# DIN attention on one core: order of layer 1, layer 2 and the masks within a slot

**Profile.** How to read it: one execution, slowest core, us unless ns; L and a number is a source line. 1 busy time by engine, 2 the same in 40 slices (tenths; PEclk the granted TensorE clock), 3 DMA queues, 4 the chain that set the end, 5 groups by cost and what they waited for, 6 DMA issues and landing times.

```text
span 340.0 us, 24187 instructions
## 1 busy us (share of the span) xinstructions
PE 325.0 (96%) x10280; PEld 219.0 (64%) x10280; DVE 308.9 (91%) x1475; ACT 257.2 (76%) x523; POOL 178.8 (53%) x204
## 2 busy tenths in 40 slices
PE   4889998999999999999999999999999999999994
PEld 3546575667676677666767667676667666676552
DVE  5779797999999999999999999999999999999781
ACT  1358687888888888888888888888888888888511
POOL 0505365456655566555665666655566555564420
PEclk9999999999999999999999999999999999999995
DMA  6652445455555545665556555555455654455000
GB/s 198 226 142 90 162 144 195 149 159 184 194 198 175 165 168 185 197 191 150 165 186 199 175 153 172 188 195 186 150 170 178 196 187 168 159 176 190 3 4 1
DMA packets 20672, 55.02 MB, mean 162 GB/s; under 512 B 10516, under 2 KB 12180, under 8 KB 20636
## 3 DMA queue, kind: packets, MB, share of 16 engines
q1 hardware_dynamic: 19784, 54.16, 48.4%
q10 hardware_dynamic: 852, 0.47, 0.6%
HBM read 54.01 MB, written 0.60 MB: 161 GB/s over the span
## 4 chain that ended last, share of the span: by engine, by line
PE 91%; DVE 3%; ACT 2%; DMA 1%; issue 1%; SPq 0%; DVEq 0%; ACTq 0%
PE x L729 25%; PE x L754 20%; PE x L781 13%; PE sc L796 12%; PE x L722 7%; PE sc L790 6%; PE x L772 3%; DVE M L452 1%; PE x L822 1%; DMA w<-in_params 1%; ACT G L380 1%; PE sc L694 1%; PE x L698 1%; DVE H L592 1%; DMA cb<-C3a 0%
## 5 line engine op out<-in xcount | busy, mean ns | idle before, releaser
L673 POOL TENSOR_TENSOR Hm<-H,M 128x800 f32<-128x800 f32 x64 | 110.7, 1730 | 132.1 <-issue 103.1
L605 DVE CUSTOM_DVE_ANT_0 junk<-sc,X 128x200 f32<-128x200 f32 x512 | 151.6, 362 | 11.2 <-PE sc L796 4.5
L380 ACT ACTIVATE G<-x 128x800 f32<-128x800 f32 x128 | 107.2, 837 | 31.0 <-PE x L729 26.6
L729 PE MATMUL x<-X,W 64*32 64x200 f32 x4000 | 120.0, 334 | 0.6 <-issue 0.4
L754 PE MATMUL x<-X,W 64*32 64x200 f32 x2048 | 98.2, 348 | 0.9 <-DVE H L592 0.6
L354 ACT ACTIVATE W<-Wc,big 128x192 f32<-128x192 f32 x256 | 94.9, 445 | 5.4 <-POOL Wc L640 5.4
L729 PEld LDWEIGHTS x<-X,W 64*32 64x32 f32 x4000 | 91.3, 137 | 2.3 <-issue 1.5
L754 PEld LDWEIGHTS x<-X,W 64*32 64x32 f32 x2048 | 55.7, 142 | 42.8 <-issue 39.8
L592 DVE SCALAR_TENSOR_TENSOR H<-x,ratio,G 128x400 f32<-128x400 f32 x128 | 75.2, 629 | 6.2 <-ACT G L390 5.4
L390 ACT ACTIVATE G<-x 128x400 f32<-128x400 f32 x128 | 57.5, 502 | 25.9 <-PE x L781 25.9
L452 DVE TENSOR_SCALAR M<-iota,lens_at 128x200 bf16<-128x200 bf16 x256 | 71.3, 340 | 0.0
(11 more groups left out here) (106 smaller groups left out, 92.2 us busy)
## 6 DMA issues: line engine op xcount, KB each, us to landing
X<-in_tokens_t SPq DMA_DIRECT2D x64, 800.0 KB, 4.4
cb<-bias_parts SPq DMA_DIRECT2D x122, 3.0 KB
cb<-bias_parts SPq DMA_DIRECT2D x122, 1.5 KB
bias_parts<-C3a SPq DMA_DIRECT2D x2, 192.0 KB, 2.5
big<-in_cbig ACTq DMA_DIRECT2D x1, 333.5 KB, 3.1
tT<-in_targets SPq DMA_DIRECT2D x1, 256.0 KB, 3.7
UT<-in_heads SPq DMA_DIRECT2D x16, 8.0 KB, 2.7
bias_parts<-C3b SPq DMA_DIRECT2D x1, 192.0 KB, 2.8
```

Of the source, the lines that this page charges most:

```text
L380: nc.scalar.activation(G1[:, s % TURN, a].rearrange("p (n m) -> p n m", n=2), x1[:, :, 0:W2C], ACT.Silu).then_inc(silu1_done, 1)
L605: last = nc.vector.tensor_tensor_reduce(out=junk[:, u], in0=sc[:, 2 * c + a, b * L:b * L + L], in1=X[:, t % TURN, u * L:u * L + L], scale= ...
L673: nc.gpsimd.tensor_tensor(Hm[:, t % TURN], H2[:, t % 2], M2[:, t % TURN], ALU.mult).then_inc(hm_done, 1)
L729: last = mm(x1[at:at + 32, r, c * L:c * L + L], weights(t, r, u, m, m + 1), X[64 * r:64 * r + 64, t % TURN, u * L:u * L + L], start=False, ...
```

**Old kernel.**

| what | value |
|---|---|
| time, median of 3 runs | 342.96 us (341.27 to 343.28) |
| the profiled execution, its span | 341.8 us, 340.0 us |
| TensorE, matmuls (PE) busy | 325.0 us, 96% |
| VectorE (DVE) busy | 308.9 us, 91% |
| ScalarE (ACT) busy | 257.2 us, 76% |
| GpSimd (POOL) busy | 178.8 us, 53% |
| VectorE busy in 30 to 75 us, 225 to 270 us (45 us each) | 39.82, 43.23 us |
| SiLU of layer 2, one bank (L390), mean | 502 ns |
| gate of layer 2, one bank (L592), mean | 629 ns |
| four masks of one tile (L452), at 229.84 us, at 55.16 us | 1.11, 0.81 us |
| first gate of layer 2, at 25.10 us, idle before it | 1.35 us |

**Computes.**

```python
def din_attention(target, seq, length, p):
    t = jnp.broadcast_to(target[:, None, :], seq.shape)
    inp = jnp.concatenate([t, seq, t - seq, t * seq], axis=-1)
    h = dice(inp @ p['aW1'] + p['ab1'], p['aal1'])      # 16 wide: layer 1
    h = dice(h @ p['aW2'] + p['ab2'], p['aal2'])        # 8 wide: layer 2
    score = (h @ p['aW3'] + p['ab3'])[..., 0]
    mask = jnp.arange(L)[None, :] < length[:, None]
    score = jnp.where(mask, score, 0.0)
    return jnp.einsum('bl,bld->bd', score, seq)
...
emb = jnp.concatenate([user_emb, pool1, target1_emb, pool2, target2_emb], axis=1)
return mlp(emb, p)
```

**Change tried.** TensorE does the first half of layer 1 of tile `s` ahead of the crossed part of layer 2 of tile `s-1`. ScalarE spreads the weights in two portions, and does layer 2's second bank behind the SiLU of layer 1's second half. VectorE makes the mask between the gates of the two banks, and the scales of the head's MLP before the loop; their parameters are loaded earlier.

```diff
@@ sync
             for t in range(3):
                 load_x(t)
+            late_parameters(0)
...
-                    if n < 9:
-                        late_parameters(n)
+                    if n < 8:
+                        late_parameters(n + 1)
                     else:
-                        load_users(n - 9)
+                        load_users(n - 8)
@@ scalar
-            def spread_weights(t):
+            def spread_weights(t, blocks=range(4)):
...
-                for g in range(4):
+                for g in blocks:
                     last = nc.scalar.activation(W[:, t % TURN, :, g, :], Wc[:, t % RS].rearrange("p (m n) -> p m n", m=3),
                                                 ACT.Identity, scale=big[:, C_G16 + g:C_G16 + g + 1])
-                last.then_inc(w_ready, 1)
+                if g == 3:
+                    last.then_inc(w_ready, 1)
...
                         nc.scalar.activation(G1[:, s % TURN, a].rearrange("p (n m) -> p n m", n=2), x1[:, :, 0:W2C],
                                              ACT.Silu).then_inc(silu1_done, 1)
+                    if a == 0 and 1 <= s < NT - 1:
+                        spread_weights(s + 1, (2, 3))
+                    if s >= 1:
+
+                        t, b = s - 1, a
+                        if a == 0:
+                            act.wait_ge(x2_done, t + 1)
+                        if t >= 2:
+                            act.wait_ge(h2_done, 2 * t - 3 + b)
+                        nc.scalar.activation(G2[:, t % 2, b * W2C:b * W2C + W2C], x2[:, b, 0:W2C],
+                                             ACT.Silu).then_inc(silu2_done, 1)
                     if a == 1 and s + 2 < NT:
-                        spread_weights(s + 2)
-                    if a == 0 and s >= 1:
-                        t = s - 1
-                        act.wait_ge(x2_done, t + 1)
-                        if t >= 2:
-                            act.wait_ge(h2_done, 2 * t - 2)
-                        for b in range(2):
-                            nc.scalar.activation(G2[:, t % 2, b * W2C:b * W2C + W2C], x2[:, b, 0:W2C],
-                                                 ACT.Silu).then_inc(silu2_done, 1)
+                        spread_weights(s + 2, (0, 1))
@@ vector
+            def head_parameters():
...
             for t in range(2):
                 mask(t)
+            head_parameters()
...
                     for b in range(2):
                         half = slice(b * W2C, b * W2C + W2C)
+                        if b == 1 and t >= 1 and t + 3 < NT:
+
+                            if t >= 2:
+                                dve.wait_ge(sc_done, t - 1)
+                            mask(t + 3)
                         dve.wait_ge(silu2_done, 2 * t + b + 1)
...
+                if s == 1:
+                    mask(2)
+                    mask(3)
...
-                if s == 1:
-                    for n in range(2, TURN):
-                        mask(n)
-                if 2 <= s and s + 3 < NT:
-
-                    mask(s + 3)
-                if 24 <= s < 31:
-                    head_parameters(s - 24)
@@ tensor
             def slot(s, turn=None):
-                if 1 <= s <= NT:
-                    t = s - 1
-                    gated = [count(2 * t - 1, turn, 2 * TURN), count(2 * t, turn, 2 * TURN)] if t else None
-                    layer2_crossed(t, gated, turn)
                 if s < NT:
...
                     layer1(s, 0)
+                if 1 <= s <= NT:
+                    t = s - 1
+                    gated = [count(2 * t - 1, turn, 2 * TURN), count(2 * t, turn, 2 * TURN)] if t else None
+                    layer2_crossed(t, gated, turn)
```

More of the change, by code:

```diff
@@ L46 @@
 T_HEAD = [0, NT // 2 - 2, NT // 2]
-S_LATE = list(range(13, 38))
+S_LATE = list(range(13, 37))
 HCOLS = [NU * t for t in T_HEAD]
@@ L534, in _ @@
                                        lens_sel[:].rearrange("p b n g -> p (b n) g"), AX_X))
+            def head_parameters():
+                of = slice(A_M1, A_M2 + 1)
+                dve.wait_ge(w32_in, 16)
+                nc.vector.tensor_copy(al[:, A_M1:A_M1 + 1], w32[:, MH2 + 1:MH2 + 2])
+                chain(nc.vector.tensor_copy(al[:, A_M2:A_M2 + 1], w16[:, R_MAL2:R_MAL2 + 1]))
+                gate_scales(A_M1, A_M2 + 1)
+                nc.vector.tensor_scalar(W2m[:], w32[:, 0:MH2], beta[:, A_M1:A_M1 + 1], None, ALU.mult)
+                nc.vector.tensor_tensor(w3m[:], w16[:, R_MW3:R_MW3 + 1], beta[:, A_M2:A_M2 + 1], ALU.mult)
+                nc.vector.tensor_scalar(mb3h[:], b1r[:, AH1 + 1:AH1 + 2], 0.5, None, ALU.mult).then_inc(head_scaled, 1)
             for t in range(2):
                 mask(t)
[L539 to L560, removed]
+            head_parameters()
             def gate1_of_head(n):
```

**After the run.** The edit cost 6.9% of the run time.

| | before | after |
|---|---|---|
| time, median | 342.5 us | 366.75 us |
| ratio, 95% interval | | 1.069 (1.064 to 1.075) |
| profiled span | 340.0 us | 364.9 us |
| one steady slot | 4.66 us | 5.08 to 5.09 us |
| VectorE busy | 308.9 us, 91% | 294.9 us, 81% |

A slot is read from the starts of GpSimd's mask multiply (Hm) of successive tiles. The span grew by 24.9 us: the first Hm starts 3.9 us later (30.32 against 26.42), from the first Hm to the last passed 320.8 us against 298.7, which is 22.1 more, and what stands behind the last is 1.1 us shorter. So the slots make nearly all of the difference. The direction was as forecast, the size three to four times what was forecast. TensorE's granted clock is 1.00 before and after until the last 25 us, so it is not the cause.

What follows compares the result with a forecast made beforehand. It took a new loop through ScalarE's order, 0.88 + 0.12 + 0.73 + 0.50 + 0.63 + 1.94 = 4.80 us against VectorE's 4.66, to bound the kernel: 8 us more over some 58 slots, less 1.5 to 2, so 349.0 us, range 342.0 to 353.5.

Steps and rivals of the forecast that it cites:

- VectorE sets the pace before, 4.66 us a slot: Steady part: VectorE's work per tile, left as it is, keeps 4.66 us a slot as floor unless masks get cheaper.
- A new loop runs layer 2, layer 1's second half, its SiLU, the second bank's SiLU and gate, crossed part, layer 2, and sets the slot: Steady slot: ScalarE's new order makes a loop of 4.80 us, longer than VectorE's 4.66, about 8 us over some 58 slots.
- From the gate's end to the end of layer 2 it is 2.81 less the half of layer 1, 1.94 us: Loop's last term: 2.81 us from H's end to next layer 2's end, less layer 1's first half (0.87), gives 1.94.
- TensorE's own order costs nothing by itself: TensorE in the steady slot: not stated; the 4.80 us sum has no separate term for a cost of its new order.
- The masks could fall from 1.11 to 0.81 us and make the kernel faster: VectorE's masks beside idle GpSimd, with less H delay: 4.56 us a slot, about 336 us; faster by over 1% given 0.14.
- The head's parameters save up to 0.15 us in seven slots: Head's parameters leave seven slots, each cost up to 0.15 us; with the second tile's earlier gate, 1.5 to 2 us saved.
- The move of the parameters' load hides in the start, and the first loop turn's one-time stalls stay: Start: the moved load hides where VectorE waits 1.35 us for ScalarE; TensorE's one-time stalls in the first turn should stay.

**Why the direction was right and the size wrong.**

The change slowed the kernel from 342.5 to 366.75 us, 0.42 us in each of some 60 slots. The forecast was 349.0 us, range 342.0 to 353.5, from a slot of 4.80 us.

**Main cause, TensorE's order (0.24 us a slot, 14 us).** With the first half of layer 1 ahead of the crossed part, and nothing else changed, the kernel took 356.6 us. The crossed part now stands directly before layer 2, and there the code has TensorE wait until its own crossed matmuls have signalled their end, here called their landing, since both accumulate in the same PSUM banks. Before, half of layer 1 (0.86 us) ran in that time. Now TensorE waits 0.17 us for its own matmuls, and the next eight take 0.36 us in place of 0.17. With 16 of layer 1's matmul records put between the crossed part and layer 2, the same order took 341.3 us, as fast as before, though the break ahead of layer 1 was still there: to cover the break at the crossed part is enough to win back all that this order cost. The wait itself, put right behind the crossed part in the kernel before, cost 20 us. The Trainium skill, "TensorEngine Tiling (Array Packing)", Gotcha 1: PSUM Pressure, has different row tiles not access one PSUM bank simultaneously; the crossed matmuls and layer 2's biases are such a pair, and no run here leaves the wait out.

A smaller part of it is x1. The SiLU of layer 1's second half must free x1 before the next first half, and only the score (0.97 us) stands between them now, where the crossed part stood as well. Shortening that SiLU by half the columns won 0.12 us a slot, 5 us. What is left of the slow start there (0.29 us for eight bias matmuls against 0.17) is not new: before, the crossed part stood behind the score and took 0.53 us in place of 0.34 without any wait for a gate. TensorE's own chain grew in all by 0.39 us, from 4.51 us (the slot from 57.29 to 61.80 us of before, in which it waited for no gate) to 4.90; VectorE's pace of 4.66 hid the first 0.15.

**Second cause, ScalarE's order (0.19 us a slot, 11 us).** With the SiLU of layer 2's second bank back ahead of layer 1's second half the kernel took 355.4 us instead of 366.75. In the full change the second bank's gate ends at 235.23 us, as TensorE is just at the crossed part (235.18), and the crossed part takes 0.60 us in place of 0.36. That it waits there for this gate is read from the times and the code, not from a wait that the profile marks.

Point by point:

- *VectorE sets the pace before, 4.66 us a slot.* Right: its gates, sums and mask follow each other without idle time, and after the change it stood idle 55.6 us before its gates. It is not quite a floor: with TensorE's new order and 16 of layer 1's matmul records behind the crossed part, most slots took between 4.50 and 4.66 us. Nor was it alone. The loop of layer 2, its SiLU, its gates, the crossed part and the next layer 2 took 1.87 + 3.13 us when the wait stood right behind the crossed part in the kernel before; less 0.32 for that break it is 4.68, an estimate, as long as VectorE's own work.
- *A new loop runs layer 2, layer 1's second half, its SiLU, the second bank's SiLU and gate, crossed part, layer 2, and sets the slot.* Right, term by term: 0.92, 0.05, 0.73, 0.53, 0.63 against 0.88, 0.12, 0.73, 0.50, 0.63.
- *From the gate's end to the end of layer 2 it is 2.81 less the half of layer 1, 1.94 us.* This step failed: it measured 2.23. Half a layer 1 was subtracted as if it were only time in the way, while it also covered the landing of the crossed matmuls, which costs a gap of 0.13 us and 0.19 us of slow restart once nothing stands there. The missing 0.29 us times 60 are 17 us, nearly the whole miss (366.75 against 349.0). The kernel before named that wait in its code, ahead of `layer2(t)`.
- *TensorE's own order costs nothing by itself.* Not said outright, but the sum had no term for it. TensorE's order alone cost 14 us, and ScalarE's on top only 11. The loop and TensorE's own chain both hold the break at the crossed part, so both explain the slot of 5.08 us; they lie within 0.2 us of each other.
- *The masks could fall from 1.11 to 0.81 us and make the kernel faster.* They did fall, and it was worth nothing: with and without them the slot was 4.90 us when TensorE's order was the new one and ScalarE's that of before. VectorE had ceased to be the limit.
- *The head's parameters save up to 0.15 us in seven slots.* The slots that had taken up to 4.9 us before are even after, but all at 5.08. The gain is inside the loss.
- *The move of the parameters' load hides in the start, and the first loop turn's one-time stalls stay.* The start grew and the stalls did not stay. The first gate starts at 27.89 us in place of 25.10, and the first Hm 3.9 us later. In the kernel before, the crossed part of the first tile (20.22) ran while layer 1 waited for x1, and layer 2 began at 22.97. With TensorE's new order alone it stands behind layer 1 (23.23), and layer 2 begins at 24.50; with the full change at 25.06. The first matmul starts 0.83 us later (5.67 against 4.84), with TensorE's order alone 0.28; what of this the moved load costs no run separates. Against that, the eight intervals behind the first Hm took 42.38 us against 41.15, which is 2.1 less than eight slots of 0.42 more would make. That such terms nearly cancel, so that 60 times 0.42 us gives the measured 25, is luck.

What is left open: the full change was not tried with the landing covered. By its loop it would gain little, as the 0.34 us of layer 1 placed there would stand between the second gate and layer 2; that is argued and not shown.

**What to carry to other kernels.**

Before a block of work is moved off a path, ask what latency it was covering: here half of layer 1 stood between matmuls and the wait for their own landing, and taking it away cost more per slot than the slack it was to win. When TensorE waits for its own results, put independent matmuls between the two; a third of a microsecond of them won back 15 us. When a path's term is a measured interval less the work moved out of it, list the waits that are left inside the interval: each may have been hidden by that work.

**What the runs showed of the hardware.**

- A wait of TensorE for its own matmuls, with nothing between, costs twice: a gap of 0.12 to 0.18 us, and then 0.36 us for eight matmuls that take 0.17 to 0.18 when they follow others. The gap begins after the matmuls' modelled end. The Trainium skill, "Perfetto Trace Analysis", Tensor Engine Instruction (MATMUL, LD_WEIGHTS), puts the reported end of a matmul at an estimate and the semaphore after PSUM has acknowledged the write; the gap in these rows agrees with that.
- Behind the score the first matmuls into x1 or x2 take longer than in a stream, also where the profile shows no wait before them: 0.53 us for 16 in place of 0.34 (kernel before, 58.27), and 0.29 us for eight in place of 0.17 (at 236.41, with the SiLU that frees x1 shortened). No run here shows why.
- Four masks took 1.11 us before, while GpSimd made weights (its Wc from 229.82 to 230.34 us ran beside the masks from 229.84), and 0.81 us after, at 233.65 us, where GpSimd was idle (Wc ended at 233.09, the next Hm began at 235.37). The kernel before shows it too: its masks at 55.16 took 0.81 us, with GpSimd idle from 55.01 to 57.37. The Trainium skill, "Perfetto Trace Analysis", Optimizing Scalar/DVE Operations, says that GpSimd and VectorE share an SBUF read port; these rows agree.
